# A cross-interaction tower on one core: the products' second factor is read from a copy of the fields in PSUM

## The chip, the core and the metric

The kernel runs on one core of a Trainium2 chip. The metric is the device time of one execution in microseconds (us); lower is better. Engines are named as in the profile: PE is TensorE (PEld its weight loads), DVE is VectorE, ACT is ScalarE, POOL is GpSimd, SP is SyncE. SBUF is the large on-chip memory, PSUM the small one that PE writes into.

## The reference

For each of 2048 samples the kernel looks up 26 rows of 32 floats, one from each embedding table (the "fields"), and forms two layers of products between fields:

```
e  = stack(tbl_f[ids[:, f]] for f in 26 fields)          # [2048, 26, 32]
x1 = einsum('bik,bjk,hij->bhk', e,  e, W1) + b1           # [2048, 128, 32]
x2 = einsum('bik,bjk,hij->bhk', x1, e, W2) + b2
z  = sum(concat([x1, x2], axis=1), axis=-1)               # [2048, 256]
h  = relu(concat([z, dense_ctx]) @ W_top1 + b_top1)       # 272 -> 512
h  = relu(h @ W_top2 + b_top2)                            # 512 -> 256
y  = h @ W_top3                                           # 256 -> 1
```

All of it is float32. The sum over k can be taken early, so what the chip needs for each sample are sums over k of products of two and of three fields, which are then multiplied with weights that are folded once at the start.

## The kernel before, in words

The 2048 samples are cut into 16 tiles of 128. A step s of the main loop works on tile s with PE while other engines prepare tile s+1 and finish tile s-1 and s-2. The order of each engine's work is written out by hand, and semaphores join the engines.

**Gathers (POOL, line 368).** For each tile POOL issues 20 indirect DMAs, one for each field whose table is not kept on the chip, into `gathered`, a ring of 5 tiles. It reads the row numbers from `idx_all` in SBUF. It waits only for the ring (`et_done` of the tile five back) and once, at tile 2, for the weights that lie in the ring at the start. The 6 "hot" fields come from tables in SBUF: DVE compares ids with row numbers (`one_hots`, line 502), PE multiplies (`pick_rows`, line 830), DVE sums three parts out of PSUM into `gathered` (`place_rows`, line 511).

**Transposes (DVE, line 523).** `transposed(t, n)` turns half n (13 fields) of tile t into `et`, with k and a quarter of the samples on the partitions. For n = 1 it waits for the placed hot rows, for both halves for the gathers.

**Products (DVE, lines 528 to 566).** `products(t, h, n)` makes, for 16 of the 32 rows r (half h) and one half n of the fields, all products of two fields into `prod[h]`. The 13 fields of a half are in groups of 4, 4, 1 and 4. `within(q)` multiplies field q with the fields of its own group up to itself, one instruction of 16 to 64 elements for each of 13 q. `across` multiplies fields of one group with those of earlier groups; its 60 products are cut into seven instructions of 128 or 144 elements which `long_at` puts between the 13 short ones. Both factors are views of `et` in SBUF; the second is broadcast. For n = 0 the block begins with a copy of the 13 fields themselves (line 534), and that copy waits until PE has read the old contents (`t_done[1]`). The last instruction of the block with n = 1 raises `prod_ready[h]`.

**Triples, layers and top (PE).** `triples(t, g, n)` (line 817) multiplies the products with a block diagonal copy of `et` (`bd`, made by ACT), 8 rows in each call, into `ps_t[n]`; its first call for a half h waits for `prod_ready[h]`. ACT copies the result into `tt`. `z2_part` (line 844) and `z1_part` (lines 852 and 854) multiply with the folded weights; `top1`, `top2` and `top3` (lines 866 to 885) do the top layers of tile s-2 within step s. `z1_part(s-1)` ends step s. With 16 tiles, the steps that start the rows of line 852 are numbered here by that end.

**DVE's order within a step s**: `products(s, 1, 0)` and `(s, 1, 1)`, 20 compares for tile s+2, two transposes for tile s+1, `place_rows(s+2, 0)`, which waits for PE's first `pick_rows` of this step, `products(s+1, 0, 0)` and `(s+1, 0, 1)`, `place_rows(s+2, 1)`.

**Start.** PE multiplies the weights into eight PSUM banks (`base_bank`, 26 matmuls), ACT copies them out (`s_base_ev`), DVE folds them (lines 449 to 490) after the products of tile 0, and PE turns the folded pieces through `cw_bank` (line 903) into `cw`. PSUM has eight banks: `ps_t` has four, and `ps_z`, `ps_1`, `ps_2`, `ps_s` one each. `ps_1` takes the 512 outputs of the first top layer, `ps_2` the 256 of the second and y.

The functions that the diff touches:

Of the kernel before, what the change touches and what calls it, by code (L numbers as in the profile page):

```python
# [5 lines left out]
P = 128  # L6
BATCH, FIELDS, DIM = 2048, 26, 32
# [3 lines left out]
M1, M2 = HID1 // P, HID2 // P  # L11
# [17 lines left out]
HALF = FIELDS // 2  # L29
# [18 lines left out]
COLS = FIELDS + 1  # L48
C_ONE, C_B = HALF, HALF + 1
AT_HALF = [0, C_B]  # L50
# [25 lines left out]
HR = DIM // 2  # L76
GR = 8
GROUPS = DIM // GR
# [12 lines left out]
CROSS = [(0, (L0, U0), (K0, L0)), (KL, (U0, V0), (K0, U0)), (KEPT, (V0, HALF), (K0, V0))]  # L91


def group(q):
    return [g for g, (a, b) in enumerate(GROUP_OF) if a <= q < b][0]
# [6 lines left out]
def within_row(q):  # L102
    row = 0
    for a, b in GROUP_OF:
        if q < b:
            return row + (q - a) * (q - a + 1) // 2, a
        row += (b - a) * (b - a + 1) // 2
# [7 lines left out]
def wait(engine, sem, count):  # L115
    if count > 0:
        engine.wait_ge(sem, count)


def build(nc, ap, tables, out):  # L120
    f32, bf16, f16, i32 = mybir.dt.float32, mybir.dt.bfloat16, mybir.dt.float16, mybir.dt.int32
    ALU, ACT = mybir.AluOpType, mybir.ActivationFunctionType
    ctx = ExitStack()
    with ctx:
# [3 lines left out]
        def pb(name, shape):  # L128
            return ctx.enter_context(nc.psum_tensor(name, shape, f32))

        def sem(name):
            return ctx.enter_context(nc.semaphore(name))
# [75 lines left out]
        def fold_own(x0, x1, c0, c1):  # L208
            if x0 < U0:
# [3 lines left out]
        ids_d = nc.dram_tensor("hot_ids_16", (TILES, HOTS * P), f16, kind="Internal").ap()  # L213


        ps_t = [pb(f"ps_t{n}", [P, 1024]) for n in range(2)]
        ps_z = pb("ps_z", [P, 512])
        ps_1 = pb("ps_1", [P, 512])
        ps_2 = pb("ps_2", [P, 512])
        ps_s = pb("ps_s", [P, 512])  # L220
        z1_ps, z2_ps = ps_z[:, 0:P], ps_z[:, P:2 * P]
        y_ps = ps_2[0:1, M2 * P:(M2 + 1) * P]
        last1_ps = [ps_t[m // 2][:, (m % 2) * 512:(m % 2) * 512 + P] for m in range(M1)]
        last2_ps = [ps_1[:, 0:P], ps_2[:, 0:P]]
        last_y_ps = ps_s[0:1, 0:P]
        dense_bank = [ps_z, ps_1, ps_2, ps_s]
        base_bank = [ps_z[:, :], ps_1[:, :], ps_2[:, :], ps_s[:, :], ps_t[0][:, 0:512], ps_t[0][:, 512:],
                     ps_t[1][:, 0:512], ps_t[1][:, 512:]]
        cw_bank = [ps_z, ps_1, ps_2]

        s_idx, s_pack, s_w2, s_dense = sem("s_idx"), sem("s_pack"), [sem("s_w2a"), sem("s_w2b")], sem("s_dense")
        s_wz, s_hot, s_ids, s_wd, s_top = sem("s_wz"), sem("s_hot"), sem("s_ids"), sem("s_wd"), sem("s_top")
# [11 lines left out]
        s_base_ps, s_base_ev = sem("s_base_ps"), sem("s_base_ev")  # L244
# [11 lines left out]
        rows_picked = [sem(f"rows_picked{i}") for i in range(2)]  # L256
        rows_placed = [sem(f"rows_placed{i}") for i in range(2)]
        bd_ready = sem("bd_ready")
        prod_ready = [sem(f"prod_ready{h}") for h in range(2)]
        t_done = [sem(f"t_done{n}") for n in range(2)]  # L260
        t_copied = [sem(f"t_copied{n}") for n in range(2)]
# [3 lines left out]
        top1_done, h1_ready = sem("top1_done"), sem("h1_ready")  # L265
        top2_done, h2_ready = sem("top2_done"), sem("h2_ready")
        y_done, y_ready = sem("y_done"), sem("y_ready")
# [11 lines left out]
        def hot_count(t):  # L279
            return t - FIRST_HOT + 1  # L280
# [93 lines left out]
        def _(dve):  # L374
            nc.vector.memset(dense_s, 0.0).then_inc(s_parts, 1)
            for p in range(2):
                last = nc.vector.memset(et[p][:, :, C_ONE:C_ONE + 1], 1.0)
# [54 lines left out]
            for h in range(2):  # L432
                for n in range(2):
                    at, none = BASE[n] + ONE_AT, BASE[n] + NONE_AT
                    nc.vector.memset(prod[h][:, :, none:none + E_AT - NONE_AT], 0.0)
                    last = nc.vector.memset(prod[h][:, :, at:at + 1], 1.0)
# [69 lines left out]
            def place_rows(t, i):  # L506
                dve.wait_ge(rows_picked[i], hot_count(t))
                fields = ROUNDS[i]
                nf = len(fields)
                f0 = (COLD + fields[0]) * DIM  # L510
                nc.vector.tensor_reduce(gathered[:, t % RING, f0:f0 + nf * DIM].rearrange("p (f k) -> p f k", k=DIM),  # L511
                                        ps_s[:, 0:nf * PARTS * DIM].rearrange("s (f i d) -> s f d i", i=PARTS, d=DIM),
                                        axis=mybir.AxisListType.X, op=ALU.add).then_inc(rows_placed[i], 1)

            def transposed(t, n):
# [9 lines left out]
                    gathered[:, b, n * HALF * DIM:(n + 1) * HALF * DIM].rearrange("p (f k) -> p f k", k=DIM)  # L525
                ).then_inc(et_done, 1)

            def products(t, h, n):
                e = et[t % 2][:, h * HR:(h + 1) * HR, :]
                dve.wait_ge(et_done, 2 * t + n + 1)  # L530
                if n == 0:

                    wait(dve, t_done[1], GROUPS * (t - 1) + GPH * (h + 1))
                    nc.vector.tensor_copy(prod[h][:, :, E_AT:E_AT + HALF], e[:, :, 0:HALF])  # L534
                f0 = AT_HALF[n]

                def within(q):
                    row, p0 = within_row(q)
                    at, count = BASE[n] + row, q - p0 + 1
                    return nc.vector.tensor_tensor(  # L540
                        prod[h][:, :, at:at + count], e[:, :, f0 + p0:f0 + q + 1],
                        e[:, :, f0 + q:f0 + q + 1].broadcast_to([P, HR, count]), ALU.mult)

                def across(row, q0, q1, p0, p1):
                    at, ny, nx = BASE[n] + X_AT + row, q1 - q0, p1 - p0
                    nc.vector.tensor_tensor(  # L546
                        prod[h][:, :, at:at + ny * nx].rearrange("p r (y x) -> p r y x", x=nx),
                        e[:, :, f0 + p0:f0 + p1].unsqueeze(2).broadcast_to([P, HR, ny, nx]),
                        e[:, :, f0 + q0:f0 + q1].unsqueeze(3).broadcast_to([P, HR, ny, nx]), ALU.mult)


                (kl, ql, pl), (klu, qu, pu), (all_, qv, pv) = CROSS
                def rows_of(row, q, p, lo, hi):
                    return row + (lo - q[0]) * (p[1] - p[0]), lo, hi, *p

                mid = (ql[0] + ql[1]) // 2
                long_at = {1: rows_of(all_, qv, pv, qv[0], qv[0] + 1), 3: rows_of(kl, ql, pl, ql[0], mid),
                           5: rows_of(all_, qv, pv, qv[0] + 1, qv[0] + 2), 7: rows_of(klu, qu, pu, *qu),
                           8: rows_of(all_, qv, pv, qv[0] + 2, qv[0] + 3), 10: rows_of(kl, ql, pl, mid, ql[1]),
                           11: rows_of(all_, qv, pv, qv[0] + 3, qv[1])}  # L560
                for q in range(HALF):
                    last = within(q)
                    if q in long_at:
                        across(*long_at[q])
                if n == 1:
                    last.then_inc(prod_ready[h], 1)

# [2 lines left out]
            transposed(0, 0)  # L570
            dve.wait_ge(s_prodc, 1)
            dve.wait_ge(s_ones, 1)
            place_rows(0, 0)
            products(0, 0, 0)
            place_rows(0, 1)
            products(0, 1, 0)
            transposed(0, 1)
            for h in range(2):
                products(0, h, 1)
            dve.wait_ge(s_base_ev, FIELDS)  # L580
            dve.wait_ge(s_own0, 1)
            fold(0)
            dve.wait_ge(s_fold, 1)
# [202 lines left out]
        def _(pe):  # L786
            pe.wait_ge(s_ident, 1)
            pe.wait_ge(s_parts, 5)
            for i, ts in enumerate(DENSE_TURNS):
                for j, t in enumerate(ts):  # L790
                    last = nc.tensor.transpose(dense_bank[i][0:STACK_ROWS, j * P:(j + 1) * P], dense_s[:, t, :],
                                               ident[:, :])
                last.then_inc(s_dn_ps, 1)
            pe.wait_ge(s_packed, 1)
            for x in range(FIELDS):
                n, g = x // HALF, group(x % HALF)
# [61 lines left out]
            def top1(t):  # L858
                if t == 0:
                    pe.wait_ge(s_wparts, 5)  # L860
                    pe.wait_ge(s_top, 16 * 2)
                pe.wait_ge(z_ready, t + 1)
                wait(pe, h1_ready, t)
                for m in range(M1):
                    cols = slice(m * P, (m + 1) * P)
                    nc.tensor.matmul(ps_1[:, cols], wt1d[:, cols], dense_t[:, t * P:(t + 1) * P],  # L866
                                     start=True, stop=False)
                    nc.tensor.matmul(ps_1[:, cols], wt1[:, 0, cols], z[:, 0, :], start=False, stop=False)  # L868
                    last = nc.tensor.matmul(ps_1[:, cols], wt1[:, 1, cols], z[:, 1, :], start=False, stop=True)  # L869
                last.then_inc(top1_done, 1)  # L870
# [25 lines left out]
            for i, turn_pieces in enumerate(CW_TURNS):  # L896
                pe.wait_ge(s_fold, 4)
                if turn_pieces[-1] >= 2 * HALF:
                    pe.wait_ge(s_own_turned, 1)
                wait(pe, s_cw_ev, i - 2)  # L900
                bank = cw_bank[i % 3]
                for j, c in enumerate(turn_pieces):
                    last = nc.tensor.transpose(bank[:, j * P:(j + 1) * P], pieces[c][0], ident[:, :])
                last.then_inc(s_cw_ps, 1)
# [55 lines left out]
            for m in range(M2):  # L960
                for c in range(M1):
                    if m == 0:
                        pe.wait_ge(last1_ready, c + 1)
                    last = nc.tensor.matmul(last2_ps[m], wt2[:, c, m * P:(m + 1) * P], h1[:, c, :],
                                            start=(c == 0), stop=(c == M1 - 1))
# [3 lines left out]
            for c in range(M2):  # L969
                pe.wait_ge(last2_ready, c + 1)  # L970
                last = nc.tensor.matmul(last_y_ps, wt3[:, c:c + 1], h2[:, c, :], start=(c == 0), stop=(c == M2 - 1))
# [121 lines left out]
```

## Time and profile before

| what | value |
|---|---|
| runs | 521.65, 525.05, 529.21 us; median 525.05 |
| profiled execution, own time | 525.1 us |
| its span, first to last instruction | 523.3 us |
| mean granted PE clock | 0.961 of full |
| PE / PEld busy | 460.7 / 441.5 us (88% / 84%) |
| DVE / ACT / POOL busy | 378.2 / 361.1 / 363.0 us (72% / 69% / 69%) |
| DMA | 17.05 MB, mean 33 GB/s |

Busy time counts an engine's own instructions. Matmuls are pipelined, so PE's share says that something was in it. An engine that is busy 70% of the time can still set the pace: POOL's time between two gathers is not counted as busy. The idle time of an engine is put down to what ended it; "issue" is time in which it waited for nothing that the profile shows. In a timeline the instructions of a line that follow each other closely are merged (x2, x20), and one DVE instruction may start before the one ahead of it has ended.

### The profile page before, as it was taken

How to read it: one execution, taken by the hardware profiler on the slowest of the kernel's cores; microseconds unless marked ns; L12 is line 12 of the kernel's file. 1: busy time of each engine (PE TensorE's matmuls, PEld its weight loads, DVE VectorE, ACT ScalarE, POOL GpSimd, SP SyncE). 2: the span in 40 equal slices, each digit the busy share in tenths (PEclk: the TensorE clock that was granted, in tenths of full speed). 3: DMA queues.
4: the chain of work that ended last, by engine and by line, in shares of the span. 5: the costliest groups of instructions: out<-in, count | busy, mean ns of one | idle time of the engine just before them, and what ended most of it. 6: DMA issues, size and time to landing. Idle time of an engine off the chain costs nothing.

```text
span 523.3 us, 13059 instructions
## 1 busy us (share of the span) xinstructions
PE 460.7 (88%) x4705; PEld 441.5 (84%) x4705; DVE 378.2 (72%) x1803; ACT 361.1 (69%) x889; POOL 363.0 (69%) x327
## 2 busy tenths in 40 slices
PE   2862865769999979998998999898999899989998
PEld 2542856769999979998998999897999799988997
DVE  5599999869696967797777878695879777845000
ACT  5582765186877759694949695967878596959742
POOL 5787877777778877777877787777777777730000
PEclk9795996979999999999999999999999999999999
DMA  8510032101111011111010101011110101000000
GB/s 277 157 39 14 8 96 44 30 13 26 21 21 27 16 28 18 31 18 32 15 33 14 34 15 34 13 21 26 20 30 18 30 16 20 15 13 4 4 7 3
DMA packets 29731, 17.05 MB, mean 33 GB/s; under 512 B 20277, under 2 KB 28645, under 8 KB 29666
## 3 DMA queue, kind: packets, MB, share of 16 engines
q1 hardware_dynamic: 19282, 10.82, 7.6%
q0 software_dynamic: 10240, 5.26, 6.5%
q8 instruction: 37, 0.61, 0.5%
q14 instruction: 28, 0.23, 0.1%
q10 hardware_dynamic: 144, 0.13, 0.1%
HBM read 14.77 MB, written 0.03 MB: 28 GB/s over the span
## 4 chain that ended last, share of the span: by engine, by line
PE 49%; POOL 27%; issue 14%; ACT 8%; DMA 1%
POOL gathered L368 27%; PE ps_t L817 23%; PE ps_z L844 12%; ACT tt L629 5%; PE ps_s L830 3%; PE ps L868 3%; ACT bd L629 3%; PE ps L878 2%; PE ps L869 2%; PE ps L885 1%; PE ps_z L854 1%; ACT late L718 1%; DMA idx_all<-in_idx 1%; PE ps_z L852 1%; PE ps L866 1%
## 5 line engine op out<-in xcount | busy, mean ns | idle before, releaser
L368 POOL DMA_INDIRECT gathered<-in_tbl,idx_all x320 | 362.2, 1132 | 100.1 <-issue 96.6
L629 ACT ACTIVATE tt<-ps_t 32x96 f32<-32x96 f32 (+5 forms) x596 | 232.8, 392 | 47.6 <-PE ps_t L817 37.0
L817 PE MATMUL ps_t<-bd,prod 128*109 128x108 f32 (+1 forms) x2048 | 219.1, 263 | 36.0 <-ACT tt L629 19.8
L817 PEld LDWEIGHTS ps_t<-bd,prod 128*109 128x109 f32 (+1 forms) x2048 | 207.1, 173 | 41.4 <-ACT tt L629 20.8
L540 DVE TENSOR_TENSOR prod<-et 128x16 f32<-128x16 f32 (+3 forms) x832 | 136.0, 198 | 0.1
L546 DVE TENSOR_TENSOR prod<-et 128x144 f32<-128x144 f32 (+1 forms) x448 | 129.9, 290 | 0.0
L844 PE MATMUL ps_z<-tt,cw 128*128 128x128 f32 x928 | 118.1, 277 | 0.7 <-ACT late L702 0.7
L629 ACT ACTIVATE bd<-et 32x864 f32<-32x864 f32 x64 | 60.2, 940 | 84.2 <-issue 67.7
L844 PEld LDWEIGHTS ps_z<-tt,cw 128*128 128x128 f32 x928 | 110.3, 192 | 1.1 <-issue 1.1
L502 DVE TENSOR_SCALAR one_hot<-ids_b,row_no 125x384 bf16<-125x384 f16 x320 | 103.8, 399 | 0.0
L830 PE MATMUL ps_s<-hot_table,one_hot 125*128 125x96 bf16 x896 | 44.3, 208 | 6.7 <-DVE gathered L511 3.6
L523 DVE STREAM_TRANSPOSE et<-gathered 128x416 f32<-128x416 f32 x32 | 31.1, 989 | 26.1 <-DMA gathered<-in_tbl,idx_all 26.0
L830 PEld LDWEIGHTS ps_s<-hot_table,one_hot 125*128 125x128 bf16 x896 | 42.1, 99 | 8.0 <-issue 3.9
L511 DVE TENSOR_REDUCE gathered<-ps_s 128x96 f32<-128x288 f32 x32 | 14.3, 447 | 47.0 <-PE ps_s L830 47.0
L878 PE MATMUL ps<-late 128*128 128x128 f32 x240 | 29.5, 276 | 0.0
L878 PEld LDWEIGHTS ps<-late 128*128 128x128 f32 x240 | 28.0, 192 | 0.0
L868 PE MATMUL ps<-late 128*128 128x128 f32 x120 | 26.3, 301 | 0.0
L869 PE MATMUL ps<-late 128*128 128x128 f32 x120 | 23.2, 275 | 0.0
L534 DVE COPY prod<-et 128x208 f32<-128x208 f32 x32 | 8.5, 267 | 19.0 <-PE ps_t L817 19.0
L710 ACT ACTIVATE late<-ps,small 128x128 f32<-128x128 f32 x60 | 17.1, 368 | 3.9 <-PE ps L869 3.5
L868 PEld LDWEIGHTS ps<-late 128*128 128x128 f32 x120 | 18.2, 192 | 0.5
L869 PEld LDWEIGHTS ps<-late 128*128 128x128 f32 x120 | 18.2, 192 | 0.0
(106 smaller groups left out, 213.1 us busy)
## 6 DMA issues: line engine op xcount, KB each, us to landing
gathered<-in_tbl,idx_all POOLq DMA_INDIRECT x320
ids_b<-hot_ids SPq DMA_DIRECT2D x16, 187.5 KB
late<-tt SPq DMA_DIRECT2D x144, 6.5 KB
bd<-in_w2t SPq DMA_DIRECT2D x2, 832.0 KB, 16.7
late<-in_wt SPq DMA_DIRECT2D x2, 512.0 KB, 3.9
tt<-in_hot SPq DMA_DIRECT2D x1, 937.5 KB
gathered<-in_wa SPq DMA_DIRECT2D x1, 840.0 KB, 6.6
tt<-in_wb SPq DMA_DIRECT2D x1, 840.0 KB, 9.5
```

The costliest lines, as they stand in the source:

```text
L368: pool.indirect_dma_start(out=gathered[:, b, f * DIM:(f + 1) * DIM], out_offset=None, in_=tables[f], in_offset=bass.IndirectOffsetOnAxis(a ...
L502: last = nc.vector.tensor_scalar(one_hot[0:HOT_P, c, js, :], ids_b[t % 2][:, js, 0:P], row_no[:, c:c + 1], None, ALU.is_equal)
L523: nc.vector.transpose(et[p][:, :, AT_HALF[n]:AT_HALF[n] + HALF].rearrange("p r f -> p f r"), gathered[:, b, n * HALF * DIM:(n + 1) * HALF ...
L540: return nc.vector.tensor_tensor(prod[h][:, :, at:at + count], e[:, :, f0 + p0:f0 + q + 1], e[:, :, f0 + q:f0 + q + 1].broadcast_to([P, HR ...
L546: nc.vector.tensor_tensor(prod[h][:, :, at:at + ny * nx].rearrange("p r (y x) -> p r y x", x=nx), e[:, :, f0 + p0:f0 + p1].unsqueeze(2).br ...
L629: return nc.scalar.activation(dst, src, ACT.Copy)
L817: last = nc.tensor.matmul(ps_t[n][0:ROWS[n], j * RW:j * RW + QUADS * COLS], prod[h][:, r - h * HR, BASE[n]:BASE[n] + ROWS[n]], bd[p][:, r, ...
L830: last = nc.tensor.matmul(ps_s[:, jj * PARTS * DIM:(jj + 1) * PARTS * DIM], one_hot[0:HOT_P, c, j, :], hot_table[:, j, c, :, :].rearrange( ...
L844: nc.tensor.matmul(z2_ps, cw[:, i, :], tt[p][:, pieces[i][1], :], start=(i == 0), stop=(i == N_PIECES - 1))
L868: nc.tensor.matmul(ps_1[:, cols], wt1[:, 0, cols], z[:, 0, :], start=False, stop=False)
L869: last = nc.tensor.matmul(ps_1[:, cols], wt1[:, 1, cols], z[:, 1, :], start=False, stop=True)
L878: last = nc.tensor.matmul(ps_2[:, m * P:(m + 1) * P], wt2[:, c, m * P:(m + 1) * P], h1[:, c, :], start=(c == 0), stop=(c == M1 - 1))
```

## The change

The 27 columns of `et` that a half h covers get a copy in a PSUM bank, `ps_e`. Each block of products first copies its 13 fields there, waits for that copy, and then reads the broadcast second factor of every product from it; the first factor still comes from SBUF. The seven pieces across groups become the three of `CROSS` (256, 128 and 576 elements) and stand ahead of the 13 short products. Two new waits guard the bank against being written while it is still read. To free the bank, `ps_2` becomes the first 256 columns of `ps_1`, y the next 128, so the first top layer waits for the y of the tile before; the third bank for turning the folded weights becomes half of `ps_t[1]`; and DVE's wait for the copied base banks moves ahead of the first products.

```diff
-        ps_2 = pb("ps_2", [P, 512])
+        ps_e = pb("ps_e", [P, 512])
...
-        y_ps = ps_2[0:1, M2 * P:(M2 + 1) * P]
+        ps_2 = ps_1[:, 0:M2 * P]
+        y_ps = ps_1[0:1, M2 * P:(M2 + 1) * P]
+        e_ps = ps_e[:, 0:HR * COLS].rearrange("p (r s) -> p r s", s=COLS)
...
-        cw_bank = [ps_z, ps_1, ps_2]
+        cw_bank = [ps_z, ps_1, ps_t[1][:, 512:]]
...
+            def mirrored_by(t, h, n):
+                return t * 4 + (n * 2 + h if t == 0 else h * 2 + n) + 1
+
             def products(t, h, n):
                 e = et[t % 2][:, h * HR:(h + 1) * HR, :]
+                f0 = AT_HALF[n]
                 dve.wait_ge(et_done, 2 * t + n + 1)
+                if n == 0:
+                    wait(dve, e_read, 2 * t + h)
+                else:
+                    wait(dve, prod_ready[1 - h], t + h)
+                nc.vector.tensor_copy(e_ps[:, :, f0:f0 + HALF], e[:, :, f0:f0 + HALF]).then_inc(e_mirrored, 1)
                 if n == 0:
                     wait(dve, t_done[1], GROUPS * (t - 1) + GPH * (h + 1))
                     nc.vector.tensor_copy(prod[h][:, :, E_AT:E_AT + HALF], e[:, :, 0:HALF])
-                f0 = AT_HALF[n]
+                dve.wait_ge(e_mirrored, mirrored_by(t, h, n))
...
                     return nc.vector.tensor_tensor(
                         prod[h][:, :, at:at + count], e[:, :, f0 + p0:f0 + q + 1],
-                        e[:, :, f0 + q:f0 + q + 1].broadcast_to([P, HR, count]), ALU.mult)
+                        e_ps[:, :, f0 + q:f0 + q + 1].broadcast_to([P, HR, count]), ALU.mult)
...
                         e[:, :, f0 + p0:f0 + p1].unsqueeze(2).broadcast_to([P, HR, ny, nx]),
-                        e[:, :, f0 + q0:f0 + q1].unsqueeze(3).broadcast_to([P, HR, ny, nx]), ALU.mult)
-                (kl, ql, pl), (klu, qu, pu), (all_, qv, pv) = CROSS
...
-                long_at = {1: rows_of(all_, qv, pv, qv[0], qv[0] + 1), 3: rows_of(kl, ql, pl, ql[0], mid),
...
+                        e_ps[:, :, f0 + q0:f0 + q1].unsqueeze(3).broadcast_to([P, HR, ny, nx]), ALU.mult)
+
+                for row, (q0, q1), (p0, p1) in CROSS:
+                    across(row, q0, q1, p0, p1)
                 for q in range(HALF):
                     last = within(q)
-                    if q in long_at:
-                        across(*long_at[q])
+                if n == 0:
+                    last.then_inc(e_read, 1)
                 if n == 1:
                     last.then_inc(prod_ready[h], 1)
...
             dve.wait_ge(s_ones, 1)
+            dve.wait_ge(s_base_ev, FIELDS)
             place_rows(0, 0)
...
-            dve.wait_ge(s_base_ev, FIELDS)
             dve.wait_ge(s_own0, 1)
             fold(0)
...
                 pe.wait_ge(z_ready, t + 1)
-                wait(pe, h1_ready, t)
+                wait(pe, y_ready, t)
                 for m in range(M1):
...
                 bank = cw_bank[i % 3]
+                if i == 2:
+                    pe.wait_ge(t_copied[1], GROUPS)
```

## Rows read from the trace of the kernel before

**Rows 1.** Waits of the whole span: engine line <- releaser: us, times, longest.
```profile
POOL gathered L368 <- issue: 96.6, 317, 0.3
DVE et L523 <- DMA gathered<-in_tbl,idx_all: 26.0, 11, 6.7
```

**Rows 2.** Windows between ends of steps: length, busy us (instructions) by engine, PE clock.
```profile
146.08:172.55 26.47, 26.47 (x290) 26.02 (x289) 21.39 (x108) 20.68 (x50) 21.15 (x18) 1.00 0.13 23
172.55:201.92 29.37, 26.73 (x290) 26.08 (x289) 21.58 (x107) 20.13 (x48) 23.89 (x19) 1.00 0.12 22
...
451.47:478.36 26.89, 24.55 (x234) 23.68 (x233) 14.25 (x86) 20.02 (x48) 9.88 (x9) 1.00 0.06 11
478.36:502.36 24.00, 24.00 (x234) 23.57 (x233) 4.85 (x33) 17.84 (x48) 0.00 (x0) 1.00 0.02 5
```

**Rows 3.** PE timeline, line 852 (start us, us): first step's end and the thirteenth.
```profile
119.61 0.39 PE L852 MATMUL ps_z<-late,wz 128*128 128x128 f32 x2
...
451.47 0.39 PE L852 MATMUL ps_z<-late,wz 128*128 128x128 f32 x2
```

**Rows 4.** POOL timeline: start us, us; tile 2's last gather, and a long one.
```profile
95.24 0.94 POOL L368 DMA_INDIRECT gathered<-in_tbl,idx_all  x1 [0.30 <-issue]
...
172.12 6.11 POOL L368 DMA_INDIRECT gathered<-in_tbl,idx_all  x1 [0.30 <-issue]
```

**Rows 5.** Line 368 in two windows, 317.7 to 323.7 and 303.4 to 317.3.
```profile
L368 POOL DMA_INDIRECT gathered<-in_tbl,idx_all x5: 940/940/944, 317.8 to 322.8; - x5
...
L368 POOL DMA_INDIRECT gathered<-in_tbl,idx_all x9: 940/947/2031, 303.4 to 315.6; - x9
```

**Rows 6.** DVE timeline of one step: start us, us, line, shape, count.
```profile
297.26 1.94 DVE L523 STREAM_TRANSPOSE et<-gathered 128x416 f32<-128x416 f32 x2
...
303.46 0.26 DVE L534 COPY prod<-et 128x208 f32<-128x208 f32 x1
303.63 0.29 DVE L540 TENSOR_TENSOR prod<-et 128x16 f32<-128x16 f32 x2
303.84 0.30 DVE L546 TENSOR_TENSOR prod<-et 128x144 f32<-128x144 f32 x1
304.05 0.34 DVE L540 TENSOR_TENSOR prod<-et 128x48 f32<-128x48 f32 x2
304.31 0.28 DVE L546 TENSOR_TENSOR prod<-et 128x128 f32<-128x128 f32 x1
304.51 0.29 DVE L540 TENSOR_TENSOR prod<-et 128x16 f32<-128x16 f32 x2
...
309.51 0.21 DVE L540 TENSOR_TENSOR prod<-et 128x64 f32<-128x64 f32 x1
...
317.37 6.49 DVE L502 TENSOR_SCALAR one_hot<-ids_b,row_no 125x384 bf16<-125x384 f16 x20
```

**Rows 7.** DVE lines by shape, 286 to 312.43: busy us, mean ns of one.
```profile
L546 DVE TENSOR_TENSOR prod<-et 128x144 f32<-128x144 f32 x16 | 4.8, 298 | 0.0
...
L540 DVE TENSOR_TENSOR prod<-et 128x64 f32<-128x64 f32 x12 | 2.6, 216 | 0.0
...
L511 DVE TENSOR_REDUCE gathered<-ps_s 128x96 f32<-128x288 f32 x2 | 0.9, 450 | 3.9 <-PE ps_s L830 3.9
```

**Rows 8.** PE timeline, the first triples of the next tile.
```profile
313.10 3.18 PE L817 MATMUL ps_t<-bd,prod 128*109 128x108 f32 x32
```

**Rows 9.** DVE timeline at the start: a product that waits for the transpose ahead of it.
```profile
46.04 0.97 DVE L523 STREAM_TRANSPOSE et<-gathered 128x416 f32<-128x416 f32 x1
47.04 0.29 DVE L540 TENSOR_TENSOR prod<-et 128x16 f32<-128x16 f32 x2
```

**Rows 10.** ACT timeline: last base copy, last copy of tile 0, a y.
```profile
34.19 0.22 ACT L629 ACTIVATE uv_mem<-ps 128x36 f32<-128x36 f32 x1
...
66.12 3.67 ACT L629 ACTIVATE tt<-ps_t 96x448 f32<-96x448 f32 x9 [0.28 <-PE ps_t L817]
...
308.10 0.27 ACT L629 ACTIVATE y<-ps 1x128 f32<-1x128 f32 x1
```

More of the change, by code:

```diff
@@ L218, in build @@
         ps_1 = pb("ps_1", [P, 512])
-        ps_2 = pb("ps_2", [P, 512])
+        ps_e = pb("ps_e", [P, 512])
         ps_s = pb("ps_s", [P, 512])
         z1_ps, z2_ps = ps_z[:, 0:P], ps_z[:, P:2 * P]
-        y_ps = ps_2[0:1, M2 * P:(M2 + 1) * P]
+        ps_2 = ps_1[:, 0:M2 * P]
+        y_ps = ps_1[0:1, M2 * P:(M2 + 1) * P]
+        e_ps = ps_e[:, 0:HR * COLS].rearrange("p (r s) -> p r s", s=COLS)
         last1_ps = [ps_t[m // 2][:, (m % 2) * 512:(m % 2) * 512 + P] for m in range(M1)]
-        last2_ps = [ps_1[:, 0:P], ps_2[:, 0:P]]
+        last2_ps = [ps_1[:, 0:P], ps_e[:, 0:P]]
         last_y_ps = ps_s[0:1, 0:P]
-        dense_bank = [ps_z, ps_1, ps_2, ps_s]
-        base_bank = [ps_z[:, :], ps_1[:, :], ps_2[:, :], ps_s[:, :], ps_t[0][:, 0:512], ps_t[0][:, 512:],
+        dense_bank = [ps_z, ps_1, ps_e, ps_s]
+        base_bank = [ps_z[:, :], ps_1[:, :], ps_e[:, :], ps_s[:, :], ps_t[0][:, 0:512], ps_t[0][:, 512:],
                      ps_t[1][:, 0:512], ps_t[1][:, 512:]]
-        cw_bank = [ps_z, ps_1, ps_2]
+        cw_bank = [ps_z, ps_1, ps_t[1][:, 512:]]
         s_idx, s_pack, s_w2, s_dense = sem("s_idx"), sem("s_pack"), [sem("s_w2a"), sem("s_w2b")], sem("s_dense")
@@ L258, in build @@
         bd_ready = sem("bd_ready")
+        e_mirrored, e_read = sem("e_mirrored"), sem("e_read")
         prod_ready = [sem(f"prod_ready{h}") for h in range(2)]
@@ L548, in across @@
                         e[:, :, f0 + p0:f0 + p1].unsqueeze(2).broadcast_to([P, HR, ny, nx]),
-                        e[:, :, f0 + q0:f0 + q1].unsqueeze(3).broadcast_to([P, HR, ny, nx]), ALU.mult)
-                (kl, ql, pl), (klu, qu, pu), (all_, qv, pv) = CROSS
-                def rows_of(row, q, p, lo, hi):
-                    return row + (lo - q[0]) * (p[1] - p[0]), lo, hi, *p
-                mid = (ql[0] + ql[1]) // 2
-                long_at = {1: rows_of(all_, qv, pv, qv[0], qv[0] + 1), 3: rows_of(kl, ql, pl, ql[0], mid),
-                           5: rows_of(all_, qv, pv, qv[0] + 1, qv[0] + 2), 7: rows_of(klu, qu, pu, *qu),
-                           8: rows_of(all_, qv, pv, qv[0] + 2, qv[0] + 3), 10: rows_of(kl, ql, pl, mid, ql[1]),
-                           11: rows_of(all_, qv, pv, qv[0] + 3, qv[1])}
+                        e_ps[:, :, f0 + q0:f0 + q1].unsqueeze(3).broadcast_to([P, HR, ny, nx]), ALU.mult)
+                for row, (q0, q1), (p0, p1) in CROSS:
+                    across(row, q0, q1, p0, p1)
                 for q in range(HALF):
                     last = within(q)
-                    if q in long_at:
-                        across(*long_at[q])
+                if n == 0:
+                    last.then_inc(e_read, 1)
                 if n == 1:
```

## The prediction

> **What bounds the kernel now.** I read the waits first, then windows cut at the end of each step, then POOL's and DVE's timelines side by side.
>
> The waits say that DVE's transposes stood 26.0 us, 11 times, for gathers that had not landed, while POOL itself waited for nothing but 0.3 us ahead of each of its 320 gathers [rows 1]. So POOL runs without a break and is still late.
>
> The windows show what that does to PE. A step takes 26.47 us where PE is busy for all of them, at a granted clock of 1.00; another takes 29.37 with 26.73 busy [rows 2]. So 26.47 us is PE's own work, and the rest is waiting for a tile that POOL delivered late. The last two steps have no hot rows to pick; PE's own work there is 24.00 us, and one of them took 26.89 [rows 2].
>
> POOL's timeline shows why it is late. A gather takes 0.94 us, and with the 0.30 ahead of it a tile of 20 takes 24.9 us, less than PE's 26.47. But some take 2.03 or even 6.11 us [rows 4, 5]. Beside DVE's 20 compares (317.37 to 323.86) five gathers took 940 to 944 ns; beside the products (303.46 to 317.4) nine took up to 2031 [rows 5, 6]. The one of 6.11 us began during products too. Compares and transposes read one tensor from SBUF, products read two. In the steady steps every gather over 1 us lies beside products; at the start a few lie beside the folding, which also adds two SBUF tensors and is not changed.
>
> **What the stalls cost.** From the end of the first step at 119.61 to that of the thirteenth at 451.47 [rows 3] there are twelve steps in 331.86 us. Without stalls they take 12 x 26.47 = 317.64; 14.2 us are lost. The step after loses 26.89 - 24.00 = 2.9, the last none. Together 17.1 us.
>
> **The change, part by part.**
>
> 1. *Second factor from PSUM.* Products then have one SBUF input, like the operations beside which gathers keep 0.94 us. I take the stall to vanish. POOL then needs 24.9 us for a tile. Tile 2's last gather is issued by 96.2 [rows 4]; the transposes begin some 15.8 us before the triples of their tile (297.26 against 313.10) [rows 6, 8], so tile 2, whose triples follow the first step's end at 119.61 [rows 3], is wanted at about 104 and each later one 26.47 after. POOL is 8 us ahead and gains 1.5 us with every tile. The gain cannot exceed 17.1 us, since PE's own work is untouched: **-17.1**. It needs no complete cure. Between the extremes, a stall that shrinks to 1.5 us a tile gives nearly the same time; one that stays whole gives nothing.
> The Trainium skill (SBUF — State Buffer, Who interferes with whom) says that a VectorE instruction with two SBUF inputs takes the read interface that GpSimd's reads need, and that one with at most one SBUF input, outside the two-port modes, does not contend. By that the sum stays as it is. The same section infers that tensor_tensor does not hold up the issue of DMAs; rows 4 and 5 show the contrary for indirect ones.
>
> 2. *What a product costs.* DVE instructions overlap, so I price by the distance of starts. 144 elements take 0.21 us, 128 take 0.20, 48 and 64 together 0.26, 16 and 32 together 0.21 [rows 6]; between 64 and 144 elements the duration grows by 82 ns, 1.03 ns an element [rows 7]. The seven long pieces cost 4 x 0.215 + 3 x 0.20 = 1.46 us a block. The three new ones cost 0.215 + 112 x 0.00103 = 0.33, 0.20, and 0.215 + 432 x 0.00103 = 0.66, together 1.19. Saved: 0.27 a block, 0.54 for the two blocks of one half h (a pair). The 13 short ones I leave as they are: their price does not depend on a long neighbour in these rows.
> No row shows a product with an operand in PSUM. The nearest is the reduce out of PSUM: 288 elements in 450 ns [rows 7], and the products' line gives 298 + 144 x 1.03 = 446 for as many. So I take no extra. The lower bound is also none; the upper one is that a product loses its overlap with the one ahead, 298 - 215 = 0.08 us each.
>
> 3. *Copies into PSUM.* 208 elements at a product's rate have 298 + 64 x 1.03 = 0.36 us, 0.28 to the next start. For n = 0 the old copy runs behind it and covers the wait. For n = 1 the products wait: a product behind a transpose that it needs started 0.03 us after that had ended [rows 9], so 0.40. A pair pays 0.68. If such a copy runs like the SBUF one of line 534 (0.26 us [rows 6]), 0.18 + 0.30 = 0.48. A pair therefore changes by +0.14 (from -0.06).
>
> 4. *Who pays.* In a steady step the second pair must be done when PE starts the next tile's triples. It ended at 309.72, PE started at 313.10 [rows 6, 8]: 3.4 us of cover, against +0.14. The first pair has more. At the start nothing covers: four pairs, of tiles 0 and 1, lie on DVE's way to the fold and to the first full step, so **+0.5** (4 x 0.14). If the cover were gone, each step would pay the pair's growth.
>
> 5. *Moved waits, all costed at nothing.* The base banks are copied out by 34.41 [rows 10], DVE reaches that place past 38. The turn through `ps_t[1]` waits for ACT's copies of tile 0, to 69.79 [rows 10]; ACT takes up the turned weights only behind those copies, in order, so PE's delay hides behind ACT. The first top layer waits for a y that is copied at 308.37 [rows 10], and it is issued behind the triples that start at 313.10 [rows 8]. The two guards of the bank wait for DVE's own earlier blocks. Behind the wait for the copy stand only products, whose readers are in part 4. No DMA moves; SP's and POOL's queues stay as they are.
>
> **Sum**: 525.1 (the profiled execution; its span is 523.3, and the median of the runs is 525.05, the same) - 17.1 + 0.5 = **508.5 us**, -3.2%.
>
> **Rivals.**
>
> *A. The PSUM operand makes every product dearer.* At 0.08 us each, a pair of 26 short and 6 long products pays 2.6 us, with part 3's 0.14 2.7. The cover of 3.4 us holds in steady steps, but the start pays 4 x 2.7 = 10.8. Time: 525.1 - 17.1 + 10.8 = 518.8, -1.2%. Against it: the reduce in rows 7. For it: no product there mixes the two memories.
> The Trainium skill (VectorE: DVE Perf Modes, The TRN2 errata) lists 58 cycles of fixed cost for an SBUF source and 120 for a PSUM source at 0.96 GHz. By that a product pays an estimated 65 ns more and the time would be near 517. The reduce's row does not agree with it.
>
> *B. The stall stays.* POOL could be stopped by any dense train of products, whatever memory the second factor is in. Then POOL paces as now and hides the rest: 525. Against it: compares are as dense (20 in 6.49 us [rows 6]) and stop nothing.
>
> *C. DVE becomes the bound.* If a mixed product also cannot start before the one ahead is wholly done, as in rows 9, it costs 0.08 + 0.03 = 0.115 us more, the pair 32 x 0.115 + 0.14 = 3.8. The loop PE's `pick_rows`, `place_rows`, second pair, next triples then exceeds its cover by 0.4 us in each of 13 steps, 5.5 us, and the start pays 15.3: 525.1 - 17.1 + 20.8 = 528.8. It turns slower than before where 4p + 13(p - 3.38) = 17.1, at p = 3.6 us a pair, 0.11 us a product; 2% slower at p = 4.2, 0.13 a product. For it: short instructions depend on overlap most.
>
> **Chances.** Forecast 0.67, A 0.14, B 0.11, C 0.08. The likeliest case by itself spans 505 to 512: from part 3's lower end (4 x -0.06, so 507.8) and the runs' own spread (-0.6 to +0.8% about the median) up to a stall that is cured in part. Adding A (to 519) gives 0.81, so the range is 504 to 519. Within 2% means 514.6 to 535.6, about what a measurement of this kernel can tell from no change. Faster takes the forecast and a part of A (0.70); the same takes the rest of A, B and the near half of C (0.25); slower the far half of C (0.05).
>
> **What would show it.** Right: gathers beside products at 0.94 us; DVE's waits for gathers near 0 in place of 26.0; steps of 26.47 throughout and the last gather around 415 to 420, not 463; the long product of 128 elements at some 0.20 us to the next start; a pair of 6.3 to 6.5 us. A is seen in products some 0.08 us further apart and a first step that ends some 10 us later than 119.61; B in gathers of 2 us and more beside products; C in PE waiting for DVE's second pair in every step. The forecast is wrong if PE's own step is not 26.47, or if a wait that I cost at nothing stands in front of one of its instructions.

## The result, and the profile after

Four runs took 507.65 to 508.96 us, median 508.12; the forecast was 508.5. Against the kernel before the ratio is 0.971, 95% interval 0.966 to 0.976. The profiled execution took 507.65 us (span 505.9), 17.45 less than the profiled one of before.

The waits of the kernel after, columns as in [rows 1], and DVE's line of transposes (busy us, mean ns, idle before). DVE's wait for gathers, 26.0 us before, is gone: 0.1 us is all that stands before its transposes. What DVE waits for now is PE.

```profile
POOL gathered L372 <- issue: 96.9, 318, 0.3
DVE gathered L515 <- PE ps_s L838: 59.6, 14, 4.5
```

```profile
L527 DVE STREAM_TRANSPOSE et<-gathered 128x416 f32<-128x416 f32 x32 | 29.3, 989 | 0.1
```

Windows between ends of steps, columns as in [rows 2]: the eighth step and the last two. PE is busy for the whole of each.

```profile
278.15:304.62 26.47, 26.47 (x291) 26.03 (x289) 21.25 (x96) 20.66 (x50) 20.01 (x22) 1.00 0.17 25
436.96:460.96 24.00, 24.00 (x235) 23.57 (x233) 13.94 (x74) 20.08 (x48) 0.00 (x0) 1.00 0.02 5
460.96:484.96 24.00, 24.00 (x235) 23.57 (x233) 4.43 (x31) 16.91 (x46) 0.00 (x0) 1.00 0.02 5
```

The ends of the first and of the thirteenth step in PE's timeline, as [rows 3]: 317.62 us for twelve steps, 12 x 26.47, where it was 331.86.

```profile
119.34 0.39 PE L860 MATMUL ps_z<-late,wz 128*128 128x128 f32 x2
...
436.96 0.39 PE L860 MATMUL ps_z<-late,wz 128*128 128x128 f32 x2
```

POOL's gathers, first in the window 295.6 to 309.0, which holds two pairs of blocks (as [rows 5]), then the last one of all in the timeline, and the line of the page for all 320, after and before (count, busy us, mean ns, idle before).

```profile
L372 POOL DMA_INDIRECT gathered<-in_tbl,idx_all x12: 940/944/953, 294.9 to 308.6; - x12
```

```profile
415.99 0.94 POOL L372 DMA_INDIRECT gathered<-in_tbl,idx_all  x1 [0.30 <-issue]
```

```profile
L372 POOL DMA_INDIRECT gathered<-in_tbl,idx_all x320 | 315.4, 986 | 99.9 <-issue 96.9
...
L368 POOL DMA_INDIRECT gathered<-in_tbl,idx_all x320 | 362.2, 1132 | 100.1 <-issue 96.6
```

In the whole run two gathers beside products take more than 0.953 us, the longest 1.00 (at 197.45). The busy time of this line measures the stalls of a run: 320 gathers at 0.944 are 302.1, so 13.3 us of stall are left, all but 0.1 of them in the first 69 us, beside the folding and the preparation of weights and tables ahead of it. Before it was 362.2 - 302.1 = 60.1. From here on "stall" is that difference.

DVE's timeline of one step, as [rows 6], and PE's first triples of the next tile, as [rows 8].

```profile
295.64 0.37 DVE L546 COPY ps_e<-et 128x208 f32<-128x208 f32 x1
295.92 0.26 DVE L550 COPY prod<-et 128x208 f32<-128x208 f32 x1
296.09 1.28 DVE L562 TENSOR_TENSOR prod<-et,ps_e 128x256 f32<-128x256 f32 x3
297.28 1.48 DVE L556 TENSOR_TENSOR prod<-et,ps_e 128x16 f32<-128x16 f32 x13
298.68 0.37 DVE L546 COPY ps_e<-et 128x208 f32<-128x208 f32 x1
299.08 1.28 DVE L562 TENSOR_TENSOR prod<-et,ps_e 128x256 f32<-128x256 f32 x3
300.28 1.48 DVE L556 TENSOR_TENSOR prod<-et,ps_e 128x16 f32<-128x16 f32 x13
```

```profile
305.29 0.93 PE L825 MATMUL ps_t<-bd,prod 128*109 128x108 f32 x8
```

A pair takes 6.12 us (295.64 to 301.76) where it took 6.26, and PE starts 3.5 us later.

### The profile page after: what moved, and what is told of

The parts are those of the page before. It is cut to its first block, busy times and chain, and to the rows that moved or that the text cites. A ratio compares the mean times of both kernels' runs of the same rounds, so it can differ in the third digit from the quotient of the medians.

```text
span 505.9 us, 12900 instructions
## 1 busy us (share of the span) xinstructions
PE 458.9 (91%) x4705; PEld 440.7 (87%) x4705; DVE 371.9 (74%) x1611; ACT 360.5 (71%) x889; POOL 316.2 (63%) x327
## 4 chain that ended last, share of the span: by engine, by line
PE 79%; DVE 3%; issue 2%; ACT 1%
PE ps_t L825 36%; PE ps_z L852 20%; PE ps_s L838 6%; PE ps L887 5%; PE ps L877 3%; PE ps L878 3%; PE ps L894 2%; PE ps_z L862 1%; DVE prod L556 1%; DVE prod L562 1%; PE ps_z L860 1%; PE ps L875 1%; DVE one_hot L506 1%; ACT tt L637 0%; PE ps_t L965 0%
## 5 line engine op out<-in xcount | busy, mean ns | idle before, releaser
L372 POOL DMA_INDIRECT gathered<-in_tbl,idx_all x320 | 315.4, 986 | 99.9 <-issue 96.9
L556 DVE TENSOR_TENSOR prod<-et,ps_e 128x16 f32<-128x16 f32 (+3 forms) x832 | 94.5, 191 | 0.0
L562 DVE TENSOR_TENSOR prod<-et,ps_e 128x256 f32<-128x256 f32 (+2 forms) x192 | 81.8, 481 | 1.1
L527 DVE STREAM_TRANSPOSE et<-gathered 128x416 f32<-128x416 f32 x32 | 29.3, 989 | 0.1
L887 PEld LDWEIGHTS ps<-late 128*128 128x128 f32 x240 | 28.0, 192 | 0.0
L546 DVE COPY ps_e<-et 128x208 f32<-128x208 f32 x64 | 23.7, 370 | 0.2
L718 ACT ACTIVATE late<-ps,small 128x128 f32<-128x128 f32 x60 | 17.1, 368 | 3.9 <-PE ps L878 3.5
L877 PEld LDWEIGHTS ps<-late 128*128 128x128 f32 x120 | 18.2, 192 | 0.5
```

The source lines that it names most:

```text
L372: pool.indirect_dma_start(out=gathered[:, b, f * DIM:(f + 1) * DIM], out_offset=None, in_=tables[f], in_offset=bass.IndirectOffsetOnAxis(a ...
L527: nc.vector.transpose(et[p][:, :, AT_HALF[n]:AT_HALF[n] + HALF].rearrange("p r f -> p f r"), gathered[:, b, n * HALF * DIM:(n + 1) * HALF ...
L556: return nc.vector.tensor_tensor(prod[h][:, :, at:at + count], e[:, :, f0 + p0:f0 + q + 1], e_ps[:, :, f0 + q:f0 + q + 1].broadcast_to([P, ...
L562: nc.vector.tensor_tensor(prod[h][:, :, at:at + ny * nx].rearrange("p r (y x) -> p r y x", x=nx), e[:, :, f0 + p0:f0 + p1].unsqueeze(2).br ...
L887: last = nc.tensor.matmul(ps_2[:, m * P:(m + 1) * P], wt2[:, c, m * P:(m + 1) * P], h1[:, c, :], start=(c == 0), stop=(c == M1 - 1))
```

## The experiments

Two parts of the change can shrink the stalls: where the second factor lies, and how the products follow each other (three pieces ahead, a copy and a wait in front of each block). The runs take them apart. The ratios are to the kernel before, with their 95% intervals. "Port" is the theory of the prediction: only an instruction with two SBUF inputs holds a gather up.

**1. The old order, second factor from PSUM.** The products of the changed kernel with the seven pieces among the short ones.

```diff
-                for row, (q0, q1), (p0, p1) in CROSS:
-                    across(row, q0, q1, p0, p1)
                 for q in range(HALF):
                     last = within(q)
+                    if q in long_at:
+                        across(*long_at[q])
```

> The changed kernel, but with the seven pieces across groups set between the short products again; the second factor still comes from PSUM. Port theory (a gather is held up only by a VectorE instruction that reads two SBUF tensors): gathers stay at 0.94 us beside products, steps at 26.47 us; a pair of blocks takes some 0.5 us more than the 6.14 us of the changed kernel, which steady steps hide and the start pays four times, 2 us: about 510 us. Order theory (three long pieces ahead of a compact train of short ones leave POOL its gaps, wherever the operand lies): long gathers come back, 518 to 526 us.

Median 511.56, ratio 0.971 (0.962 to 0.979); stall 315.1 - 302.1 = 13.0, all steps as in the changed kernel. Run 6 is this kernel with both factors in SBUF and nothing else changed, and its stall is 54.5: the place of the factor alone ends the stalls. The gathers' lines of the two runs:

```profile
L372 POOL DMA_INDIRECT gathered<-in_tbl,idx_all x320 | 315.1, 985 | 99.8 <-issue 96.9
...
L372 POOL DMA_INDIRECT gathered<-in_tbl,idx_all x320 | 356.6, 1114 | 100.2 <-issue 97.2
```

The start is longer, by more than the 2 us expected (first step's end at 123.71, in the changed kernel 119.34); 2 us of that had passed before the first block (its copy starts at 41.54 against 39.42). That point lies differently in every run.

**2. The new order and copies, both factors from SBUF.**

```diff
-                        e_ps[:, :, f0 + q:f0 + q + 1].broadcast_to([P, HR, count]), ALU.mult)
+                        e[:, :, f0 + q:f0 + q + 1].broadcast_to([P, HR, count]), ALU.mult)
...
-                        e_ps[:, :, f0 + q0:f0 + q1].unsqueeze(3).broadcast_to([P, HR, ny, nx]), ALU.mult)
+                        e[:, :, f0 + q0:f0 + q1].unsqueeze(3).broadcast_to([P, HR, ny, nx]), ALU.mult)
```

> The changed kernel with its copies into PSUM, its waits and its three pieces, but the products read both factors from SBUF. Port theory: the stalls are back, gathers of 2 us and more beside products, POOL over 27 us a tile, steps over 26.47 us from about the third on: 520 to 530 us. Order theory: as the changed kernel, 507 to 510 us.

Median 508.65, ratio 0.967 (0.959 to 0.975): as fast as the changed kernel, and not what the port theory's numbers said. The page's line for the gathers:

```profile
L372 POOL DMA_INDIRECT gathered<-in_tbl,idx_all x320 | 342.2, 1069 | 100.0 <-issue 97.2
```

The stalls are back, as that theory says, but only 40.1 us, some 13 of them at the start. The other 27 us over 16 tiles are 1.7 a tile: POOL needs 26.6, PE 26.47, and POOL's lead covers the rest. So the order theory was right on the time and wrong on its reason (the stalls are not gone), the port theory right on the stalls and wrong on how many.

**3. First factor from PSUM, second from SBUF.**

```diff
-                        prod[h][:, :, at:at + count], e[:, :, f0 + p0:f0 + q + 1],
-                        e_ps[:, :, f0 + q:f0 + q + 1].broadcast_to([P, HR, count]), ALU.mult)
+                        prod[h][:, :, at:at + count], e_ps[:, :, f0 + p0:f0 + q + 1],
+                        e[:, :, f0 + q:f0 + q + 1].broadcast_to([P, HR, count]), ALU.mult)
```

(and the same in `across`)

> The changed kernel with the two places swapped: the first factor, which is not broadcast in the short products, comes from PSUM, the second from SBUF. Port theory: one SBUF tensor is one SBUF tensor, so gathers at 0.94 us and 508 us (507 to 510). Rival (it is the second operand's reading, broadcast in SBUF, that holds POOL up): stalls are back, 518 to 526 us.

508.52 us in a single run, stall 315.0 - 302.1 = 12.9. Which of the two factors lies in SBUF does not matter.

**4. One block of two with both factors in SBUF.**

```diff
+                second = e_ps if n == 0 else e
```

> The changed kernel, but the blocks of the second half of the fields (n = 1) read both factors from SBUF, those of the first half one from PSUM. Port theory: long gathers only beside the n = 1 blocks, about half of the 47 us of stalls, 1.5 us a tile, so POOL at 26.2 to 26.6 us a tile against PE's 26.47; with its lead of some 8 us POOL is hardly ever late: 508 to 512 us. If half the stalls cost half the gain: 516 us.

Median 510.14, ratio 0.970 (0.963 to 0.978); stall 326.3 - 302.1 = 24.2, of which 11 beside products; all steps as in the changed kernel. With half of the products on two SBUF inputs the stall beside products is 11 us, with all of them (run 2) 27: it falls with their share, and a part of it costs nothing.

**5. The order alone**: the kernel before, three pieces ahead, no copy.

```diff
-                (kl, ql, pl), (klu, qu, pu), (all_, qv, pv) = CROSS
...
+                for row, (q0, q1), (p0, p1) in CROSS:
+                    across(row, q0, q1, p0, p1)
                 for q in range(HALF):
                     last = within(q)
-                    if q in long_at:
-                        across(*long_at[q])
```

> The kernel before with one edit: the three pieces across groups ahead of the 13 short products, in place of seven pieces among them. Both factors from SBUF, no copy into PSUM, no new wait. Gap theory (a gather that needs the port waits until DVE has a gap between two products, and a compact row of short products, which are started no faster than one per 0.09 to 0.10 us, has gaps; long pieces set among them close these): stalls beside products near the 27 us of the run with both factors in SBUF, not 47; POOL at 26.6 us a tile keeps up; steps 26.47; and without the copies the start is some 2.5 us shorter: 504 to 508 us. Wait theory (it was the wait for the copy, once a block, that let gathers through): stalls near 47 us as before, 520 to 527 us.

Median 527.87, ratio 1.005 (0.999 to 1.010): nothing gained. Stall 361.2 - 302.1 = 59.1. The gap theory falls.

**6. The copies alone**: run 1 with both factors from SBUF (the edit of run 2).

> The changed kernel with both factors from SBUF and the seven pieces set among the short products again; the copies into PSUM and their waits stay. Gap theory: stalls near 47 us, steps above 26.47 from about the third on: 520 to 530 us. Wait theory: stalls near 27 us, 509 to 513 us.

Median 519.0, ratio 0.984 (0.975 to 0.992), stall 356.6 - 302.1 = 54.5: by the ratio some half of the changed kernel's gain, and neither theory's number. The first step ends at 126.92, 7.6 us later than in the changed kernel, which adds as much to POOL's lead. The twelfth step (27.81 us) is the first over 26.47: by then POOL has used it up.

**7. Seven pieces ahead**: the kernel before, all pieces ahead of the short products.

```diff
+                for q in long_at:
+                    across(*long_at[q])
                 for q in range(HALF):
                     last = within(q)
-                    if q in long_at:
-                        across(*long_at[q])
```

> The kernel before with its seven pieces, all ahead of the 13 short products; both factors from SBUF. Gap theory: the compact row of short products is what counts, so stalls near 27 us and steps of 26.47: 506 to 511 us. Count theory (fewer instructions, that is 16 a block in place of 20, make fewer stalls): stalls near 47 us, 520 to 527 us.

Median 524.64, ratio 1.002 (0.997 to 1.008), stall 360.0 - 302.1 = 57.9. The order by itself is worth nothing.

So order and copies shrink the stalls together and hardly alone. Where a held gather gets through shows in run 5, POOL's timeline and then DVE's:

```profile
302.26 1.95 POOL L368 DMA_INDIRECT gathered<-in_tbl,idx_all  x1 [0.30 <-issue]
304.52 1.15 POOL L368 DMA_INDIRECT gathered<-in_tbl,idx_all  x1 [0.30 <-issue]
```

```profile
300.61 1.54 DVE L540 TENSOR_TENSOR prod<-et 128x16 f32<-128x16 f32 x13
302.07 1.28 DVE L546 TENSOR_TENSOR prod<-et 128x256 f32<-128x256 f32 x3
303.28 1.56 DVE L540 TENSOR_TENSOR prod<-et 128x16 f32<-128x16 f32 x13
```

The first gather ends at 304.21, so by a gather's own 0.94 it was let go at 303.27, where the long pieces give way to the short products at 303.28. The second was let go at 304.73, as that row ends (304.84) and no product follows. Between two blocks (as at 302.07) nothing lets one through in this kernel: the next block's long pieces follow at once, and of the eight gathers that were held across such a place in the whole run none was let go there. In run 2 a copy with one SBUF input and a wait stand there.

The change to a 16-element product lets many gathers go, but not every one. In the kernel before, the gather of 6.11 us [rows 4] was let go at 172.12 + 6.11 - 0.94 = 177.29, at the compares; a 16-element product had taken over from a longer one seven times while it was held. The first, the last, and the end, in DVE's timeline:

```profile
172.30 0.29 DVE L540 TENSOR_TENSOR prod<-et 128x16 f32<-128x16 f32 x2
...
176.45 0.28 DVE L540 TENSOR_TENSOR prod<-et 128x16 f32<-128x16 f32 x2
...
177.33 1.04 DVE L502 TENSOR_SCALAR one_hot<-ids_b,row_no 125x384 bf16<-125x384 f16 x3
```

**8. A memset of one element between the two blocks** of run 5.

```diff
+                if n == 0:
+                    nc.vector.memset(spare[:, 2 * t + h:2 * t + h + 1], 0.0)
```

> The run with the three pieces ahead, both factors from SBUF and no copy into PSUM, and one memset of one element behind each block of the first half (n = 0), so that an instruction without an SBUF input stands between two blocks. Release theory (a held gather gets the port where DVE's next instruction reads no second SBUF tensor, or where a product of 16 elements follows a longer one; the run with copies had such a place between two blocks, the run without had none): stalls beside products fall from 46 us to about 27 (22 to 32), POOL keeps up, steps 26.47, and without copies the start is 2 us shorter than the changed kernel's: 504 to 509 us. Wait theory (only DVE's idle gap at a semaphore lets a gather through): stalls stay at 42 to 48 us, 519 to 527 us.

Median 512.55, ratio 0.974 (0.966 to 0.982), stall 351.5 - 302.1 = 49.4, 36 of them beside products. The time lies between the two theories. All seven gathers of this run that were held when such a memset came were let go there, where none of eight was in run 5.

**9. The same memset with 208 elements.**

```diff
+                if n == 0:
+                    nc.vector.memset(spare[:, (2 * t + h) % 8, :], 0.0)
```

> The run with the three pieces ahead and one memset between the two blocks of a half, but the memset has 208 elements (some 0.2 us) in place of one. If a held gather needs DVE to be off its second SBUF input for longer than a memset of one element lasts: stalls beside products fall from the 36 us of that run to about 27 (22 to 31), steps 26.47 throughout, 504 to 508 us. If it was the semaphore's wait in the run with copies that let the gathers through: stalls stay at 33 us or more and steps over 26.47 us appear, 509 to 516 us.

Ratio 0.965 (0.959 to 0.971), median 509.52; stall 343.0 - 302.1 = 40.9, 27 beside products, as in run 2, and all steps as in the changed kernel. The time is just above the 504 to 508 us of the first theory; stall and steps are as it says. No semaphore was waited for, so it was not the wait. DVE and POOL around such a memset, in their timelines:

```profile
305.66 1.55 DVE L541 TENSOR_TENSOR prod<-et 128x16 f32<-128x16 f32 x13
307.20 0.23 DVE L558 MEMSET spare<- 128x208 f32 x1
307.35 1.23 DVE L547 TENSOR_TENSOR prod<-et 128x256 f32<-128x256 f32 x3
```

```profile
306.87 1.16 POOL L369 DMA_INDIRECT gathered<-in_tbl,idx_all  x1 [0.30 <-issue]
```

The gather that came 0.33 us ahead of the memset was let go at 307.09, as the row of products ended and the memset came next (307.20), and not 1.2 us later behind the long pieces. So were all 13 that were held when such a memset came. Why the longer memset leaves less stall than the short one, which also let every held gather go, stays open.

**10 and 11. What the rest of the stall is worth.** One of the six hot fields is gathered by POOL instead of picked by PE, once with both factors in SBUF (run 2) and once in the changed kernel.

```diff
-HOT = [20, 23, 24, 25, 2, 10]
+HOT = [20, 23, 24, 2, 10]
...
-HOT_CHUNKS_OF = [10, 10, 10, 10, 8, 8]
-ROUNDS = [range(0, 3), range(3, 6)]
+HOT_CHUNKS_OF = [10, 10, 10, 8, 8]
+ROUNDS = [range(0, 3), range(3, 5)]
```

> The run with both factors from SBUF in the new order, and besides one of the six hot fields is gathered by POOL instead of picked by PE: 21 gathers a tile. Port theory: POOL needs 26.6 + 1.25 + some stall = 27.9 to 28.0 us a tile, PE 26.47 less 10 matmuls at 0.043 = 26.04; POOL is late again: some 20 to 24 us over 13 tiles less a lead of 8: 516 to 524 us. If the remaining stalls did no harm at all: 502 to 504 us.

> The changed kernel, with one of the six hot fields gathered by POOL instead of picked by PE: 21 gathers a tile. Port theory with PE as the bound: POOL needs 26.2 us a tile, PE 26.47 less 10 matmuls at 0.043 = 26.04, and POOL's lead of 8 us covers the difference over 13 tiles (2.3 us); steps 26.04: 500 to 504 us, where the same edit with both factors from SBUF took 525.7. If POOL with 21 gathers is the bound after all: 508 to 512 us.

With both factors in SBUF a single run took 525.74 us, more than the 516 to 524 expected: POOL is late again. With one in PSUM the median is **498.77, ratio 0.950 (0.945 to 0.955)**, the fastest version here and somewhat below the 500 to 504 expected; the page's lines for the gathers of the two, and a step of the second:

```profile
L372 POOL DMA_INDIRECT gathered<-in_tbl,idx_all x336 | 358.4, 1067 | 104.6 <-issue 101.2
```

```profile
L372 POOL DMA_INDIRECT gathered<-in_tbl,idx_all x336 | 329.7, 981 | 104.7 <-issue 102.1
```

```profile
143.37:169.41 26.04, 26.04 (x280) 25.60 (x279) 19.82 (x95) 20.71 (x50) 19.65 (x22) 1.00 0.16 24
```

**12. DVE's cover.** The changed kernel with 26 more short products a block.

```diff
+                for i in range(2):
+                    for q in range(HALF):
+                        row, p0 = within_row(q)
+                        count, at = q - p0 + 1, i * WITHIN + row
+                        nc.vector.tensor_tensor(
+                            spare[:, :, at:at + count], e[:, :, f0 + p0:f0 + q + 1],
+                            e_ps[:, :, f0 + q:f0 + q + 1].broadcast_to([P, HR, count]), ALU.mult)
```

> The changed kernel with the 13 short products of each block made two more times into a spare tile: 26 more instructions a block, 2.8 us a block, 5.6 us a pair. The prediction's cover: a pair has some 3.5 us to spare in a steady step, so each of 13 steps pays 5.6 - 3.5 = 2.1 us (28.5 in place of 26.47), and the start, where nothing covers, pays 4 x 5.6 = 22 us: 556 us. If DVE has no such cover: steps of 32 us and some 600; if it is covered wholly by PE's work: steps of 26.47 and 530.

604.5 us in a single run, near the figure for no cover. A step as a window, columns as in [rows 2]:

```profile
175.91:209.17 33.26, 29.55 (x291) 28.88 (x289) 32.02 (x199) 20.67 (x50) 25.31 (x27) 0.90 0.14 23
```

DVE is busy for 32.02 of 33.26 us. The 3.5 us in front of one wait are not what DVE has to spare.

## Why the prediction was right, and where it was not

**The bound and the gain (-17.1).** Right. Twelve steps of 26.47 and two of 24.00 are PE's own work, and the 17.1 us were waiting for POOL: 14.24 of them returned between the two rows of the first and thirteenth step, 2.9 in the step after, and the last gather is issued at 416, as the forecast's 415 to 420. Where POOL stays late (before, runs 5 to 8 and 10) the span ends 60.3 to 60.6 us after the last gather's start; in the changed kernel it is 89.9, so POOL no longer sets the end.

**What made POOL late.** Right for the second factor: run 1 against run 6, and the changed kernel and run 3 against run 2, end the stalls by the factor's place alone, and run 4 by its share. That a mixed product does not hold a gather up was argued from compares; here it is shown, with 1.00 us as the longest gather beside products, where it was 6.11. The Trainium skill's statement (SBUF — State Buffer, Who interferes with whom) that a VectorE instruction with at most one SBUF input, outside the two-port modes, does not contend with GpSimd agrees.

**Incomplete: part 2 priced the order of the products by DVE's time alone.** Run 2 shows that new order and copies would have brought the same 508 us with both factors in SBUF, by cutting the stall from 60.1 to 40.1 us. So 508 us alone is no proof of the port: the forecast would have come out just the same by this second way, which it did not have. The sentence that a stall of 1.5 us a tile gives nearly the same time was right, and it is why the time alone cannot tell the two apart; runs 10 and 11, 525.74 against 498.77 us, can.

**What a product costs.** No extra for PSUM, as taken, and the three long pieces take the 1.19 us that part 2 gave them (296.09 to 297.28). Rival A fell, and with it the estimate of 65 ns more a product from the Trainium skill's table of fixed costs (VectorE: DVE Perf Modes, The TRN2 errata). Mean ns of one in the changed kernel, then in run 2 with both factors in SBUF:

```profile
L562 DVE TENSOR_TENSOR prod<-et,ps_e 128x576 f32<-128x576 f32 x64 | 47.8, 747 | 0.0
L556 DVE TENSOR_TENSOR prod<-et,ps_e 128x16 f32<-128x16 f32 x256 | 39.8, 177 | 0.0
```

```profile
L562 DVE TENSOR_TENSOR prod<-et 128x576 f32<-128x576 f32 x64 | 48.0, 749 | 0.0
L556 DVE TENSOR_TENSOR prod<-et 128x16 f32<-128x16 f32 x256 | 41.7, 183 | 0.0
```

**The pair and the start.** +0.14 us a pair became -0.14, and 6.12 is outside the 6.3 to 6.5 that was named as a sign. The copies cost what was said (0.28 and 0.40 to the next start), but 13 short products in a row take 1.40 us (297.28 to 298.68). Part 2 left them as they were; the pair of before leaves an estimated 1.54 for them (6.26 less 0.17 for the copy, 2 x 1.46 and 0.08 of overlap, halved). The start's +0.5 became -0.3, within what its loads differ between runs.

**Wrong: rival C's point of decision.** It took the 3.4 us ahead of PE's triples as DVE's cover, and put the break-even at 3.6 us more a pair. But DVE is busy 21.4 us of a step of 26.47 [rows 2], so two pairs may grow by only 2.5 us each before DVE itself sets the step. Run 12 paid 6 us a step, not the 2.1 that its expectation took from this cover.

**Moved waits.** Right: from the first step's end to the fifteenth's all steps are PE's own 26.47 or 24.00 us.

## What to carry to other kernels

Where POOL issues indirect DMAs beside a long train of VectorE instructions with two SBUF inputs, compare the gathers' durations beside that train with those elsewhere; one of the two factors in PSUM ended the stall here at no cost per product, for a copy of 0.28 to 0.40 us a block. If PSUM is full, an instruction without a second SBUF input between blocks can be enough: here one of 0.23 us after 16 products cut the stall beside products from 46 to 27 us. And when two engines pace almost alike, a cure that looks complete in the time may be half a cure: load the cured engine a little more (here by one gather) and see.

## What the runs showed of the hardware

- A gather that meets products with two SBUF inputs can be held across a whole train of them, up to 6.11 us [rows 4]; in the changed kernel, with one factor in PSUM, the longest beside products took 1.00 us.
- In the eight kernels all of whose products have two SBUF inputs (before, runs 2 and 5 to 10) no gather from 70 us on stayed held past the start of a DVE instruction that is not a product: a compare, a reduce, a copy, a memset of 59 ns (7 of 7 in run 8) or one of 0.23 us (13 of 13 in run 9). Inside a train many are let go where a 16-element product takes over from a longer one, but the gather of 6.11 us passed seven such places; what decides there stays open. That order and copies help only together is argued from these places, not shown.
- The 20 compares in 6.49 us, each with one SBUF tensor and one column of scalars, held up nothing before or after the change: from 70 us on the longest gather beside compares and no product took 0.947 us.
